# End of attention in a cross-attention and mixture-of-experts kernel: where the shared expert's weights are split, and the order of the last steps

## The chip, the cores and the metric

One core of a Trainium2 chip runs the whole kernel as one program. The metric is the device time of one execution in microseconds; the median of several executions counts.

## What is computed

x is 16 batches of 100 rows of 256; the context is 16 batches of 361 rows of 192. A cross-attention with 16 heads of 64 is followed by a feed-forward layer with a shared expert and one of 7 routed experts per row.

```python
x = x + xattn(layernorm(x), ctx)        # q = x Wq; k, v = ctx Wkv; softmax(q k / 8) v Wproj + bproj
h = layernorm(x)
shared = (silu(h sw1.T) * (h sw3.T)) sw2.T               # 704 inner columns
logits = clip(h router.T + bias, -50, 50)
p, sel = top 1 of sigmoid(logits)
switched = p * expert[sel](h)                            # 7 experts of the shared one's form
x = x + 0.5 / (0.5 + p) * shared + switched / (0.5 + p)
```

## The kernel before

All matmuls of full precision are made of three products of halves: a tensor is rounded (the _hi part, by a copy on ScalarE or GpSimd) and the rest (the _lo part) is a subtraction, mostly on VectorE.

**Attention.** There are 16 batches of 8 pairs of heads: 128 steps, n = 0 to 127, plus 3 more in which the pipeline drains. One Python function step(it, u) per engine writes one step; u counts the 16 steps of an iteration (two batches), g = u % 8, b is the batch. Iterations 1 to 6 are a hardware loop, the first and the last are written out, and in the last u runs from 0 to 18; after(it, u) adds work behind a step of the last iteration. In a step TensorE computes, in this order: scores of pair n (L648, it waits for the exp of pair n - 1), in odd steps the product of probabilities and V (pv, L664) of two pairs, in even ones the output projection (L676), the transposes of the probabilities of pair n - 1 (L686), at g = 0 the router product (L632), a part of V (L581, g = 1 to 6), at g = 7 the transposes of the normalised x (L626), and q and K of pair n + 2 (L560, L568, L573). VectorE takes the maximum of the scores (nmax, L1133), subtracts for kT_lo (L1105), inverts the row sums once the exp is done (rinv, L1138), copies the transposed probabilities (pT, L1149), subtracts for o_lo (L1153), and does the pieces of the layer norm of x1, the result of attention: sum at g = 2 (L1159), statistics, normalisation at g = 6 (L1086), and the addition of the router's bias (take_logits, L1125). ScalarE does the exp (L915), and copies V, K, q and o_hi out of PSUM. GpSimd multiplies the probabilities with rinv (L484), splits q, adds the projection's bias to x (L497) and takes the power for rstd (L505, L510). Each engine executes its own instructions in order; only semaphores tie them.

**Memory.** The weights of K and V are in w_raw, w_hi and w_lo, K ahead of V. The shared expert's weights (w_sh, 2 x 1408 columns for gate and up, 1536 for down) are loaded over w_raw early in attention, and their split overwrites w_hi and w_lo (w_hi_row, w_lo_row), so no part may be written before the last matmul that reads what lies there. PSUM has 8 banks: scores in 0 and 1, transposes in 2 and 3, o in 4, projection in 5, K and q in 6, V in 7, which the transposes of x and the logits also use.

**End of attention, before.** round_shared (ScalarE, L898) and rest_of_shared (VectorE, L1212) split the shared weights in three pieces, in steps 126, 127 and 128. split_x (L952, L1217) splits the first 400 rows of x behind u = 10. choose (L1255 to L1262) chooses the experts of batches 0 to 13 behind u = 12. The shared expert works in 4 chunks of 400 rows. A chunk has 6 up blocks (shared_up, L750, 12 matmuls of 400 columns, the last block 6), each followed by silu (L961), the product with the other half (mult_h, L1225), h_hi (L967) and h_lo (L1231), and then 4 down products (shared_down, L785), which need all h_lo. Blocks 0 and 1 of the first chunk are in the drained steps 128 and 129, block 2 behind them, then the transposes of x1 of batch 15, block 3, the router product of batch 15, blocks 4 and 5. weigh (L1268 to L1276) turns the logits of 14 batches into weights. When x1 of batch 15 is summed, the first experts are loaded over what attention used (L383).

## Time and profile before

| | |
|---|---|
| median of 3 runs | 855.51 us (855.22 to 855.84) |
| the profiled execution | 856.86 us, span 855.1 us |
| TensorE matmuls | 814.9 us busy, 95% |
| VectorE | 477.9 us, 56% |
| ScalarE | 423.4 us, 50% |
| GpSimd | 443.9 us, 52% |
| mean granted clock of TensorE | 0.972 |
| chain that ended last | TensorE 83%, VectorE 8%, ScalarE 4%, DMA 2% |

The span runs from the first to the last instruction; the profiled time has 1.8 us around it. A granted clock of 1.00 is 2.4 GHz, 0.50 is 1.2 GHz; a mean between them is a mixture of both. Attention fills the span from about 20 to 614 us, the up blocks of the shared expert run until 710 us, its last down products behind them, then the routed tiles. In a timeline a row is an instruction, or several merged; the number in square brackets is how long its engine stood idle ahead of it, and which instruction ended that. In the list of waits the releaser is the one that the wait ended with.

### The profile page before, as it was taken

The page shows a single profiled execution, that of the slowest core. Times are in us where ns is not written, and L with a number is a line of the kernel's source. Part 1 is how long each engine was busy: PE and PEld are TensorE (multiplying, and loading weights), DVE is VectorE, ACT ScalarE, POOL GpSimd, SP SyncE. Part 2 cuts the span into 40 slices and gives each one's busy share as a digit, 9 for nine tenths or more (in the row PEclk, how much of TensorE's full clock was granted, in tenths as well). Part 3 has the DMA queues.
Part 4 walks back from the last instruction along what each step waited for, and adds up shares of the span by engine and source line. Part 5 has one row for each costly group of instructions (what it writes and reads, how often), then busy time and mean ns, then how long its engine had stood idle before and what let it go on. Part 6 is the DMA issues. An engine that isn't in the chain of part 4 may idle for free.

```text
span 855.1 us, 17922 instructions
## 1 busy us (share of the span) xinstructions
PE 814.9 (95%) x6366; PEld 689.2 (81%) x6367; DVE 477.9 (56%) x1022; ACT 423.4 (50%) x1173; POOL 443.9 (52%) x533
## 2 busy tenths in 40 slices
PE   7899999999999999999999999999789998999994
PEld 5688888888888888888888888887688887788873
DVE  4485656655565655656556565556665453555552
ACT  4454545555554554555555455555452233466551
POOL 1457566565665656656565656654300710566663
PEclk9699999999999999999999999999889999899998
DMA  8810000000000000000000000000070311922111
GB/s 284 268 49 19 2 19 2 18 0 17 17 0 17 0 17 17 0 17 0 17 17 0 17 0 0 2 1 2 1 313 21 87 48 59 401 36 35 29 19 17
DMA packets 18520, 40.38 MB, mean 47 GB/s; under 512 B 2380, under 2 KB 13908, under 8 KB 17460
## 3 DMA queue, kind: packets, MB, share of 16 engines
q1 hardware_dynamic: 14946, 36.03, 12.4%
q0 software_dynamic: 3184, 3.30, 2.3%
q10 hardware_dynamic: 354, 0.58, 0.3%
q8 instruction: 22, 0.36, 0.2%
q14 instruction: 14, 0.11, 0.0%
HBM read 32.06 MB, written 8.16 MB: 47 GB/s over the span
## 4 chain that ended last, share of the span: by engine, by line
PE 83%; DVE 8%; ACT 4%; DMA 2%; issue 1%; POOL 1%; SPq 0%; POOLq 0%; DVEq 0%; ACTq 0%
PE ps L568 10%; PE ps L686 10%; PE ps L581 10%; PE ps L664 8%; PE ps L648 7%; PE ps L560 7%; PE ps L830 7%; PE ps L676 6%; PE ps L841 4%; PE ps L785 4%; PE ps L587 4%; PE ps L750 4%; DVE nmax L1133 1%; ACT probs L915 1%; PE ps L573 1%
## 5 line engine op out<-in xcount | busy, mean ns | idle before, releaser
L484 POOL TENSOR_TENSOR probs<-probs,rinv 100x722 f32<-100x722 f32 x128 | 178.2, 1392 | 141.6 <-DVE rinv L1138 141.6
L1133 DVE TENSOR_REDUCE nmax<-ps 100x2 f32<-100x722 f32 x128 | 116.1, 907 | 123.1 <-PE ps L648 122.9
L915 ACT ACTIVATE probs<-ps,nmax 100x361 f32<-100x361 f32 x256 | 142.3, 564 | 62.7 <-DVE nmax L1133 62.6
L884 ACT ACTIVATE v_sb<-ps 121x512 f32<-121x512 f32 x96 | 57.3, 598 | 182.2 <-PE ps L587 182.2
L686 PE MATMUL ps<-ident,probs 100*121 100x100 f32 x768 | 106.9, 275 | 0.9 <-POOL probs L484 0.9
L686 PEld LDWEIGHTS ps<-ident,probs 100*121 100x121 f32 x768 | 92.5, 186 | 9.6 <-POOL probs L484 1.2
L1149 DVE COPY pT<-ps 121x600 f32<-121x600 f32 x128 | 98.1, 766 | 0.5 <-PE ps L686 0.5
L469 POOL TENSOR_TENSOR q_hi<-q_raw,one 128x100 fp32r<-128x100 f32 x128 | 45.8, 358 | 100.3 <-ACT q_raw L879 100.2
L560 PEld LDWEIGHTS ps<-xnT,wq_sb 128*128 128x128 f32 x512 | 74.9, 193 | 17.3 <-DVE kT_lo L1105 7.0
L532 POOL TENSOR_TENSOR w_up_lo<-w_ex,w_up_hi 128x1408 fp32r<-128x1408 f32 x16 | 52.9, 3308 | 63.7 <-DMA out<-x_sb 30.4
L560 PE MATMUL ps<-xnT,wq_sb 128*128 (+1 forms) x512 | 78.3, 276 | 6.0 <-DVE kT_lo L1105 4.4
L664 PEld LDWEIGHTS ps<-pT,v_sb 121*64 121x64 f32 x1536 | 68.6, 138 | 16.7 <-issue 16.2
L664 PE MATMUL ps<-pT,v_sb 121*64 121x100 f32 x1536 | 81.1, 255 | 0.1
L1138 DVE RECIPROCAL rinv<-rsum 100x2 f32<-100x2 f32 x128 | 21.3, 166 | 106.6 <-ACT probs L915 106.6
L876 ACT ACTIVATE kT_hi<-ps 128x362 fp32r<-128x362 f32 x128 | 60.0, 469 | 38.2 <-PE ps L573 37.1
L1105 DVE TENSOR_TENSOR kT_lo<-ps,kT_hi 128x362 fp32r<-128x362 f32 x128 | 67.1, 524 | 3.2 <-ACT q_raw L879 3.1
L648 PE MATMUL ps<-kT_hi,q_lo 64*100 64x362 f32 x256 | 55.5, 339 | 1.2 <-ACT probs L915 1.2
L471 POOL TENSOR_TENSOR q_lo<-q_raw,q_hi 128x100 fp32r<-128x100 f32 x128 | 51.3, 401 | 10.1
L573 PE MATMUL ps<-yb_ll,w_hi 64*128 64x362 f32 x128 | 55.4, 436 | 0.0
L568 PE MATMUL ps<-ya_hi,w_hi 128*128 128x362 f32 x128 | 53.0, 414 | 0.0
L648 PE MATMUL ps<-kT_lo,q_hi 64*100 64x362 f32 x256 | 52.7, 326 | 0.0
L648 PE MATMUL ps<-kT_hi,q_hi 64*100 64x362 f32 x256 | 52.3, 323 | 0.0
(173 smaller groups left out, 1951.2 us busy)
## 6 DMA issues: line engine op xcount, KB each, us to landing
w_ex<-experts SPq DMA_DIRECT2D x7, 2176.0 KB, 13.8
y_raw<-ylay SPq DMA_DIRECT2D x15, 364.0 KB, 3.1
xs_dram<-zeros SPq DMA_DIRECT2D x1, 2838.0 KB, 18.8
w_sh<-experts SPq DMA_DIRECT2D x1, 2176.0 KB, 9.3
xs<-xs_dram SPq DMA_DIRECT2D x16, 129.0 KB, 2.1
out<-x_sb SPq DMA_DIRECT2D x4, 400.0 KB
x_sb<-x SPq DMA_DIRECT2D x3, 400.0 KB
w_sh<-wkv SPq DMA_DIRECT2D x2, 512.0 KB, 8.2
```

The source lines that it names most:

```text
L484: pool.tensor_tensor(probs[:, buf, :, 0:LKV], probs[:, buf, :, 0:LKV], rinv[:, buf, :].unsqueeze(2).broadcast_to([LQ, 2, LKV]), ALU.mult). ...
L560: last = pe.matmul(acc[:, Q_AT:Q_AT + LQ], wq_sb[:, k, cols], xnT[:, k, bass.ds(b * LQ, LQ)], start=k == 0, stop=k == CC - 1)
L568: pe.matmul(acc[:, 0:LKE], w[:, 0, a, cols], y[:, par, 0:LKE], start=i == 0, stop=False)
L573: return pe.matmul(acc[:, 0:LKE], w_hi[rows, 0, 1, cols], yb_ll[rows, par, 0:LKE], start=False, stop=True)
L581: pe.matmul(acc[:KT, :], y[:, par, rows], w[:, 1, a, cols], start=m == 0, stop=False)
L648: last = pe.matmul(ps_s[:LQ, h, 0:LKE], qq[rows, buf, :], kk[rows, buf, :], start=m == 0, stop=m == 2)
L664: last = pe.matmul(ps_o[64 * h:64 * h + 64, i * LQ:(i + 1) * LQ], v_sb[:, j, cols], pT[:, i, j, h, :], start=j == 0, stop=j == NKT - 1)
L686: last = pe.transpose(ps_t[:KT, h, j * LQ:(j + 1) * LQ], probs[:, 1 - buf, h, j * KT:(j + 1) * KT], ident[:LQ, :LQ])
L915: last = act.activation(probs[:, buf, h, 0:LKV], ps_s[:LQ, h, 0:LKV], ACT.Exp, bias=nmax[:, buf, h:h + 1], scale=1.0, accum_out=rsum[:, bu ...
L1105: dve.tensor_tensor(kT_lo[:, g % 2, :], acc[:, 0:LKE], kT_hi[:, g % 2, :].bitcast(F32), ALU.subtract).then_inc(kq_lo_ready, 1)
L1133: dve.tensor_reduce(nmax[:, buf, :], ps_s[:LQ, :, 0:LKV], AX.X, ALU.max, negate=True).then_inc(nmax_ready, 1)
L1149: dve.tensor_copy(pT[:, 1 - buf, :, :, :].rearrange("p j h q -> p h j q"), ps_t[:KT, :, 0:NKT * LQ].rearrange("p h (j q) -> p h j q", j=NK ...
```

## The change

- V's weights lie in front of K's in w_raw, w_hi and w_lo (VALUE = 0, KEY = 1), and the host lays them so. The array of the shared expert is laid by blocks: for each block of 128 its gate columns and beside them its up columns.
- The shared weights are split in four pieces: the columns of block 0, of blocks 1 and 2, of blocks 3 to 5 (each of both k halves: 512, 1024 and 1280 columns), and the down weights (1536). ScalarE rounds them in steps 124, 125, 127 and 128, VectorE takes the rest in steps 125, 127, 128 and behind step 129, the first three between kT_lo and rinv.
- split_x moves to step 116 (ScalarE) and 117 (VectorE); choose is cut in two, largest in step 121 and choose in step 123, both between kT_lo and rinv; the exp of the largest logits to step 124.
- Up block 0 of the first chunk goes behind step 127, into banks 6 and 7, block 1 behind step 128, block 2 behind step 129, block 3 behind step 130, blocks 4 and 5 behind x1 of batch 15. gate_bank gives the banks.
- x1 of batch 14 is normalised behind o_lo of step 127 in place of step 126; its transposes and its router product come behind steps 129 and 130. The router product of batch 15 comes behind block 4 in place of block 3.

The diff, cut to this (indices of K and V elsewhere only change their name):

```diff
@@ -58,7 +58,8 @@
 EARLY = 3
 WITH_WEIGHTS = E - 2
 KNOWN = B - 2
-WS_AT = (0, W13, CC * W13, WROW)
+WS_AT = (0, 256, 768, W13)
+VALUE, KEY = 0, 1
 SKIP = 8192.0
...
@@ -333,6 +334,16 @@
                 return b, g + 1
             return (b + 1, g - 5) if 5 <= g < 7 else (b, None)
+        def shared_part(row, i):
+
+            if i == len(WS_AT) - 1:
+                return row[:, CC * W13:WROW]
+            return row[:, 0:CC * W13].rearrange("p (k n) -> p k n", k=CC)[:, :, WS_AT[i]:WS_AT[i + 1]]
+
+        def gate_bank(c, m):
+
+            return (6, 0, 2, 0, 2, 6)[m] if static(c) and c == 0 else 2 * (m % 2)
+
         def pairs_left(it, u, ahead):
...
             x_in = x.rearrange("b q c -> q b c")
-            sp.dma_start(w_raw[:, 0, :, 0:K_FIRST], wkv[:, 0, :, 0:K_FIRST]).then_inc(ld_wk[0], 16)
+            sp.dma_start(w_raw[:, KEY, :, 0:K_FIRST], wkv[:, KEY, :, 0:K_FIRST]).then_inc(ld_wk[0], 16)
             sp.dma_start(wq_sb[:, :, 0:K_FIRST], wq_in[:, :, 0:K_FIRST]).then_inc(ld_wq[0], 16)
             sp.dma_start(ident[:], eye).then_inc(ld_id, 16)
-            sp.dma_start(w_raw[:, 1, :, 0:512], wkv[:, 1, :, 0:512]).then_inc(ld_wv[0], 16)
-            sp.dma_start(w_raw[:, 0, :, K_FIRST:HD], wkv[:, 0, :, K_FIRST:HD]).then_inc(ld_wk[1], 16)
...
@@ -685,10 +696,10 @@
                         for j in range(NKT):
                             last = pe.transpose(ps_t[:KT, h, j * LQ:(j + 1) * LQ], probs[:, 1 - buf, h, j * KT:(j + 1) * KT], ident[:LQ, :LQ])
                     last.then_inc(pT_in_psum, 1)
-                if g == 0 and not (static(b) and b < 2):
+                if g == 0 and not (static(b) and (b < 2 or b == B)):
                     pe.wait_ge(xnT_ready, b + 2)
-                    if static(b) and b == B:
+                    if static(b) and b == 2:
                         pe.wait_ge(ld_router, 48)
                     route()
                 vb, vi = v_unit(b, g)
...
                         pe.wait_ge(y_split, b + 2)
                     pe.wait_ge(v_ready, VU * vb + vi)
                     project_v(vi, vpar, ps_v)
-                if g == PAIRS - 1 and steps_left(it, u):
+                if g == PAIRS - 1 and not (static(b) and b + 1 >= B):
                     pe.wait_ge(v_ready, VU * (b + 1) + (0 if static(b) and b + 1 >= B else 2))
                     if not (static(b) and b + 2 >= B):
...
                     pe.wait_ge(h_raw_ready, i - 1)
-                bank = 2 * (m % 2)
+                bank = gate_bank(c, m)
                 for side in range(1 if m == IC - 1 else 2):
...
@@ -752,25 +763,33 @@
             def after(it, u):
+                if u == PER - 1:
+                    pe.wait_ge(v_ready, VU * B)
+                    pe.wait_ge(wsh_ready, 1)
+                    shared_up(0, 0)
                 if u == PER:
-                    pe.wait_ge(wsh_ready, CC)
-                    shared_up(0, 0)
+                    pe.wait_ge(wsh_ready, 2)
+                    shared_up(0, 1)
                 if u == PER + 1:
-                    shared_up(0, 1)
+                    pe.wait_ge(h_raw_ready, 1)
+                    pe.wait_ge(x1n_ready, B - 1)
+                    transpose_x(1).then_inc(xt_ready, 1)
+                    shared_up(0, 2)
             each_step(pe, step, after)
-            shared_up(0, 2)
-
+            pe.wait_ge(xnT_ready, B + 2)
+            route()
+            pe.wait_ge(wsh_ready, 3)
+            shared_up(0, 3)
             pe.wait_ge(logit_ready, B - 1)
             pe.wait_ge(x1n_ready, B)
             transpose_x(1).then_inc(xt_ready, 1)
-            shared_up(0, 3)
+            shared_up(0, 4)
             pe.wait_ge(xnT_ready, B + 3)
             route()
-            shared_up(0, 4)
             shared_up(0, 5)
-            pe.wait_ge(wsh_ready, CC + 1)
+            pe.wait_ge(wsh_ready, 4)
             def shared_down(c):
...
@@ -918,6 +937,8 @@
                     act.wait_ge(pv_ready, groups_before(it, u, 1))
                     act.activation(o_hi[:].rearrange("p i q -> p (i q)"), ps_o[:, 0:2 * LQ], ACT.Copy).then_inc(o_hi_ready, 1)
+                if static(it) and n == STEPS - 3:
+                    round_shared(1)
                 vb, vi = v_unit(b, g)
                 if vi is not None and steps_left(it, u) and not (static(vb) and vb >= B):
                     v_copy(VU * vb + vi + 1, vi)
@@ -926,16 +947,16 @@
                 if static(it) and n == 0:
                     act.wait_ge(ld_wv[1], 16)
-                    w_round(1, slice(512, HD))
+                    w_round(VALUE, slice(512, HD))
                 if static(it) and 1 <= n < 3:
                     groups = slice(4 * n - 4, 4 * n)
                     act.wait_ge(ld_wp, 16)
                     act.activation(wp_hi[:, groups], wp_raw[:, groups], ACT.Copy).then_inc(wp_hi_ready, 1)
-                if static(it) and STEPS - AHEAD <= n < STEPS - AHEAD + CC + 1:
-
-                    round_shared(n - (STEPS - AHEAD))
-                if g == PAIRS - 1 and steps_left(it, u):
+                if static(it) and n == STEPS - 4:
+
+                    round_shared(0)
+                if g == PAIRS - 1 and not (static(b) and b + 1 >= B):
                     if not (static(b) and b == 0):
...
                     act.wait_ge(h_raw_ready, i)
-                act.activation(silu_c[:rows], ps[:rows, 2 * (m % 2), 0:CHN], ACT.Silu).then_inc(silu_ready, 1)
+                act.activation(silu_c[:rows], ps[:rows, gate_bank(c, m), 0:CHN], ACT.Silu).then_inc(silu_ready, 1)
             def round_h(c, m):
...
-                if u == PER - AHEAD - 4:
+                if u == 4:
                     split_x(0)
-                if u == PER - AHEAD:
+                if u == PER - 4:
                     prob_of_logits(1, 0, KNOWN)
+                if u == PER - 1:
+                    round_shared(2)
+                if u == PER:
+                    silu_of(0, 0)
+                    round_h(0, 0)
+                    round_shared(3)
+                    silu_of(0, 1)
+                if u == PER + 1:
+                    round_h(0, 1)
+                    take_x1n(B - 2)
+                    silu_of(0, 2)
+                    round_h(0, 2)
+
+            def take_x1n(b):
+
+                act.wait_ge(x1n_ready, b + 1)
+                act.activation(xr[:, b, 0:C], xn[:, 1, :], ACT.Copy).then_inc(xr_ready, 1)
+                act.wait_ge(xt_ready, b + 4)
+                copy_xT(1, b).then_inc(xnT_ready, 1)
             each_step(act, step, after)
-            silu_of(0, 0)
-            round_h(0, 0)
-            silu_of(0, 1)
-            round_h(0, 1)
-            silu_of(0, 2)
-            act.wait_ge(x1n_ready, B)
-            act.activation(xr[:, B - 1, 0:C], xn[:, 1, :], ACT.Copy).then_inc(xr_ready, 1)
-            act.wait_ge(xt_ready, B + 3)
-            copy_xT(1, B - 1).then_inc(xnT_ready, 1)
-            round_h(0, 2)
-            for m in range(3, IC):
+            silu_of(0, 3)
+            round_h(0, 3)
+            take_x1n(B - 1)
+            for m in range(4, IC):
                 silu_of(0, m)
                 round_h(0, m)
...
@@ -1133,6 +1166,8 @@
                     dve.tensor_reduce(nmax[:, buf, :], ps_s[:LQ, :, 0:LKV], AX.X, ALU.max, negate=True).then_inc(nmax_ready, 1)
                 if past(n, 0) and pairs_left(it, u, AHEAD - 1):
                     kq_lo(n + AHEAD, u + 1)
+                if static(it) and it > 0:
+                    meanwhile(u)
                 if steps_left(it, u):
                     dve.wait_ge(exp_done, n + 1)
                     dve.reciprocal(rinv[:, buf, :], rsum[:, buf, :]).then_inc(rinv_ready, 1)
@@ -1163,11 +1198,8 @@
                         x1_moments()
                     if g == 5:
                         x1_variance(bo)
-                if static(it) and STEPS - AHEAD <= n < STEPS - AHEAD + CC + 1:
-
-                    rest_of_shared(n - (STEPS - AHEAD))
                 if static(it) and n == 0:
-                    w_rest(3, 1, slice(512, HD))
+                    w_rest(3, VALUE, slice(512, HD))
                 if static(it) and it == 0 and 1 <= u < 3:
                     groups = slice(4 * u - 4, 4 * u)
...
@@ -1188,7 +1220,7 @@
                     variance(2)
                 if static(it) and it == 0 and u == 13:
                     dve.wait_ge(ld_router, 48)
-                if g == 6 and steps_left(it, u):
+                if g == 6 and not (static(b) and b + 1 >= B):
                     if static(b) and b == 0:
                         dve.wait_ge(rstd_ready, 2)
@@ -1202,14 +1234,13 @@
                         dve.wait_ge(xt_ready, b + 2)
                         dve.wait_ge(xnT_ready, b + 2)
                         normalise(bo, 1, x1n_ready)
-                if g == 0 and not (static(b) and b < 2):
+                if g == 0 and not (static(b) and (b < 2 or b == B)):
                     take_logits(b - 2)
             def rest_of_shared(i):
-                cols = slice(WS_AT[i], WS_AT[i + 1])
                 dve.wait_ge(wsh_hi_ready, i + 1)
-                dve.tensor_tensor(w_lo_row[:, cols], w_sh[:, cols], w_hi_row[:, cols].bitcast(F32), ALU.subtract).then_inc(wsh_ready, 1)
+                dve.tensor_tensor(shared_part(w_lo_row, i), shared_part(w_sh, i), shared_part(w_hi_row, i).bitcast(F32), ALU.subtract).then_inc(wsh_ready, 1)
             def split_x(c):
...
@@ -1245,21 +1277,24 @@
             lmax, ex, kmax, dmax, prob, tw, cs, pos_f = (small[:, i, :] for i in range(8))
             desc = const_slice(cst, "desc")
-            def choose(lo, hi):
-
-                def over_e(v):
-                    return v[:, lo:hi].unsqueeze(2).broadcast_to([LQ, hi - lo, E])
-
-                here = desc.unsqueeze(1).broadcast_to([LQ, hi - lo, E])
...
+
                 dve.wait_ge(logit_ready, hi)
                 link(dve.tensor_scalar(logit[:, lo:hi], logit[:, lo:hi], 50.0, -50.0, ALU.min, ALU.max))
                 link(dve.tensor_reduce(lmax[:, lo:hi], logit[:, lo:hi], AX.X, ALU.max))
                 dve.tensor_scalar(kmax[:, lo:hi], lmax[:, lo:hi], SATURATED, None, ALU.min).then_inc(lmax_ready, 1)
                 link(dve.tensor_scalar(key[:, lo:hi], logit[:, lo:hi], SATURATED, None, ALU.min))
-                link(dve.tensor_tensor(tmp[:, lo:hi], key[:, lo:hi], over_e(kmax), ALU.is_equal))
+
+            def choose(lo, hi):
+
+                here = desc.unsqueeze(1).broadcast_to([LQ, hi - lo, E])
+                link(dve.tensor_tensor(tmp[:, lo:hi], key[:, lo:hi], over_e(kmax, lo, hi), ALU.is_equal))
                 link(dve.tensor_tensor(tmp[:, lo:hi], tmp[:, lo:hi], here, ALU.mult))
                 link(dve.tensor_reduce(dmax[:, lo:hi], tmp[:, lo:hi], AX.X, ALU.max))
-                dve.tensor_tensor(onehot[:, lo:hi], here, over_e(dmax), ALU.is_equal).then_inc(onehot_ready, 1)
+                dve.tensor_tensor(onehot[:, lo:hi], here, over_e(dmax, lo, hi), ALU.is_equal).then_inc(onehot_ready, 1)
             def weigh(i, lo, hi):
...
+            def meanwhile(u):
+
+                if u == 5:
+                    split_x(0)
+                if u == PAIRS + 1:
+                    largest(0, KNOWN)
+                if u == PAIRS + 3:
+                    choose(0, KNOWN)
+                if u == PER - 3:
+                    rest_of_shared(0)
+                if u == PER - 1:
+                    rest_of_shared(1)
+                if u == PER:
+                    rest_of_shared(2)
+
+            def normalise_x1(b):
+
+                dve.wait_ge(rstd_ready, b + 4)
+                dve.wait_ge(xt_ready, b + 3)
+                dve.wait_ge(xnT_ready, b + 3)
+                normalise(b, 1, x1n_ready)
+
+            last_b = B - 1
+
             def after(it, u):
-                if u == PER - AHEAD - 4:
-                    split_x(0)
-                if u == PER - AHEAD - 2:
-                    choose(0, KNOWN)
+                if u == PER - 1:
+                    normalise_x1(last_b - 1)
+                if u == PER:
+                    mult_h(0, 0)
+                    rest_of_h(0, 0)
                 if u == PER + 1:
-                    mult_h(0, 0)
+                    mult_h(0, 1)
+                    rest_of_shared(3)
+                    rest_of_h(0, 1)
+                    mult_h(0, 2)
             each_step(dve, step, after)
-            last_b = B - 1
             dve.wait_ge(x1_ready, B)
             x1_stats(last_b)
             dve.wait_ge(stats1, B)
             x1_moments()
             x1_variance(last_b)
-            rest_of_h(0, 0)
-            mult_h(0, 1)
-            dve.wait_ge(rstd_ready, B + 3)
-            dve.wait_ge(xt_ready, B + 2)
-            dve.wait_ge(xnT_ready, B + 2)
-            normalise(last_b, 1, x1n_ready)
-            rest_of_h(0, 1)
-            shared_h(0, 2)
+            take_logits(last_b - 1)
+            rest_of_h(0, 2)
+            normalise_x1(last_b)
             shared_h(0, 3)
             take_logits(last_b)
             weigh(1, 0, KNOWN)
@@ -1315,6 +1372,7 @@
                 dve.wait_ge(down_ready, b + 1)
                 dve.scalar_tensor_tensor(row_of(b), ps[:LQ, 4 + j % 2, 0:C], cs[:, bass.ds(b, 1)], row_of(b), ALU.mult, ALU.add).then_inc(xacc_ready, 1)
+            largest(KNOWN, B)
             choose(KNOWN, B)
             shared_acc(0, 0)
             split_x(1)
@@ -1434,9 +1492,10 @@
             each_tile(dve, routed, used)
-def lay_expert(w1, w2, w3):
-
-    up = np.concatenate([w1[:IM], w3[:IM], w1[IM:], w3[IM:]]).T
+def lay_expert(w1, w2, w3, together=IM):
+
+    full = [w[i:i + together] for i in range(0, IM, together) for w in (w1, w3)]
+    up = np.concatenate(full + [w1[IM:], w3[IM:]]).T
     down = np.zeros((IC * 128, C), w2.dtype)
     down[:I] = w2.T
```

## Rows read from the trace of the kernel before

**Rows 1.** Page, part 2: busy tenths of TensorE and its granted clock, 40 slices.
```profile
PE   7899999999999999999999999999789998999994
...
PEclk9699999999999999999999999999889999899998
```

**Rows 2.** Waits of TensorE, 587 to 650: engine line <- releaser: us, times, longest.
```profile
PE ps L676 <- DVE o_lo L1153: 2.7, 1, 2.7
PE ps L785 <- DVE h_lo L1231: 2.0, 2, 1.2
PE ps L626 <- DVE hT L1086: 1.7, 2, 1.0
PE ps L560 <- DVE kT_lo L1105: 1.4, 2, 0.8
```

**Rows 3.** Windows: us, busy (x) of PE PEld DVE ACT POOL, clock, DMA, GB/s.
```profile
608.00:614.00 6.00, 2.97 (x17) 2.81 (x18) 3.85 (x7) 4.83 (x10) 1.39 (x1) 0.82 0.01 3
614.00:620.00 6.00, 6.00 (x40) 5.38 (x40) 2.38 (x3) 0.14 (x1) 0.00 (x0) 0.61 0.00 0
...
637.00:643.00 6.00, 6.00 (x28) 5.46 (x29) 3.49 (x14) 1.90 (x2) 0.00 (x0) 0.53 0.58 250
```

**Rows 4.** Timeline of TensorE: start us, us, engine, line, operation, shapes, idle.
```profile
559.27 0.39 PE L648 MATMUL ps<-kT_hi,q_lo 64*100 64x362 f32 x2
...
564.22 0.38 PE L648 MATMUL ps<-kT_hi,q_lo 64*100 64x362 f32 x2
...
586.09 0.38 PE L648 MATMUL ps<-kT_hi,q_lo 64*100 64x362 f32 x2
...
592.13 0.37 PE L648 MATMUL ps<-kT_hi,q_lo 64*100 64x362 f32 x2
...
604.32 0.41 PE L648 MATMUL ps<-kT_hi,q_lo 64*100 64x362 f32 x2 [0.75 <-ACT probs L915]
...
606.38 0.88 PE L686 MATMUL ps<-ident,probs 100*121 100x100 f32 x6
...
623.88 0.53 PE L750 MATMUL ps<-x_hi,w_lo 128*128 128x400 f32 x2
...
624.24 0.53 PE L750 MATMUL ps<-x_lo,w_hi 128*128 128x400 f32 x2
```

**Rows 5.** Timeline of VectorE, 562 to 636 us.
```profile
562.19 0.17 DVE L1138 RECIPROCAL rinv<-rsum 100x2 f32<-100x2 f32 x1 [0.82 <-ACT probs L915]
...
588.23 0.99 DVE L1217 TENSOR_TENSOR x_lo<-xnT,x_hi 128x800 fp32r<-128x800 f32 x1 [2.52 <-ACT x_hi L952]
...
595.91 0.84 DVE L1255 TENSOR_SCALAR logit<-logit 100x98 f32<-100x98 f32 x1
...
605.57 1.84 DVE L1212 TENSOR_TENSOR w_lo<-w_sh,w_hi 128x1408 fp32r<-128x1408 f32 x1 [0.43 <-ACT w_hi L898]
...
614.56 1.75 DVE L1212 TENSOR_TENSOR w_lo<-w_sh,w_hi 128x1536 fp32r<-128x1536 f32 x1
...
622.94 0.42 DVE L1159 TENSOR_TENSOR x_sb<-x_sb,ps 100x256 f32<-100x256 f32 x1 [0.32 <-PE ps L676]
...
632.43 0.56 DVE L1225 TENSOR_TENSOR h_raw<-silu_c,ps 128x400 f32<-128x400 f32 x1
...
635.38 0.57 DVE L1231 TENSOR_TENSOR h_lo<-h_raw,h_hi 64x400 fp32r<-64x400 f32 x1 [0.60 <-ACT h_hi L967]
```

**Rows 6.** Timeline of ScalarE, 604 to 621 us.
```profile
604.16 1.38 ACT L898 ACTIVATE w_hi<-w_sh 128x1408 fp32r<-128x1408 f32 x1
...
620.21 1.28 ACT L961 ACT_TABLE_LOAD   x1
```

**Rows 7.** Timeline of GpSimd, 624 to 625 us.
```profile
624.37 0.81 POOL L510 TENSOR_TENSOR rstd<-rstd,expo 100x1 f32<-100x1 f32 x1 [12.51 <-DVE rstd L1121]
```

**Rows 8.** Lines 497 and 1086: ns min/median/max, first and last start us, forms.
```profile
L497 POOL TENSOR_TENSOR x_sb<-x_sb,bp_sb x16: 735/784/2104, 59.2 to 605.9; 100x256 f32 x12, 100x256 f32<-100x256 f32 x4
...
L1086 DVE TENSOR_SCALAR hT<-x_sb,mv,rstd x32: 403/828/1025, 11.9 to 625.2; 100x256 f32 x24, 100x256 f32<-100x256 f32 x8
```

38 lines of the change are left out of this document (22 added, 16 removed).

## Prediction

> **What bounds the kernel now.** I read the page first. TensorE is busy for 95% of the span, and the two places where its line in the slices dips and its granted clock falls are the start and the slices around 600 to 640 us [rows 1]. So a change at the end of attention is worth what TensorE stands idle there or runs at the lower clock. The list of TensorE's waits from 587 to 650 us gives the idle part: 2.7 us for o_lo, 2.0 us in two waits for h_lo, 1.7 us in two for the normalised x1, 1.4 us in two for kT_lo [rows 2], and 0.75 us for the exp of the last step but one [rows 4]; 8.5 us in all. The windows give the clock part: the mean granted clock is 0.82 from 608 to 614 us, 0.61 from 614 to 620, and 0.53 from 637 to 643, with TensorE busy all 6 us of the last two slow windows, so about half of what it does at the lower level is lost [rows 3]. In full steps of attention TensorE has no such wait; there its own work is the bound.
>
> **Steps 116 to 126.** I number steps 0 to 127; 123 begins at 586.09 and 124 at 592.13, 6.04 us apart, where the same pair of steps one batch earlier is 4.95 us apart (559.27 to 564.22) [rows 4]. The difference of 1.1 us is VectorE's subtraction for x_lo: it waited 2.5 us for ScalarE's x_hi at the end of step 122 and stood ahead of nmax and kT_lo of step 123, for which TensorE then waited [rows 5]. The change moves x_hi to the end of step 116 and x_lo into step 117, behind kT_lo, where VectorE idles 0.82 us for the exp [rows 5]. The 0.99 us then cost 0.2 us there. x_hi, 800 columns, is 0.8 us by ScalarE's rate [rows 6] and delays one exp by some 0.5 us; TensorE needs that exp two microseconds later: nothing. The 1.1 us comes back. The choice of experts for 14 batches (eight small operations) stood ahead of nmax of step 125 from 595.9 us on, the first alone 0.84 us [rows 5], and caused the second kT_lo wait; with the restart TensorE lost 0.8 us there. In halves in the idle slots of steps 121 and 123 it costs at most 0.3 us of rinv each, with more than 1 us to spare before TensorE transposes. So step 126 begins 1.9 us earlier. Rounding of the shared weights starts now in step 124: a two-run piece of 512 columns, then 1024 in step 125. I take ScalarE by proportion from 1408 columns in 1.38 us (0.5 and 1.0 us) [rows 6], VectorE from 800 columns in 0.99 and 1536 in 1.75 us, so about 0.17 us and 1.03 ns a column (0.70, 1.22, and 1.49 us for 1280) [rows 5]. The first piece delays the exp of step 125 by 0.3 us, the second the last k and q by 0.5 us, and either is needed 0.5 us later or more: hidden; without that cover they cost these 0.3 and 0.5 us. The step from 126 to 127 stays 3.16 us, since nothing fills the 0.75 us wait for exp [rows 4]. Step 127 starts at 604.32 - 1.9 = 602.4 us. The V weights in front of K change addresses alone and no size: zero at the start of the kernel. They let the first blocks be rounded while K of the last pairs is still in use.
>
> **Steps 127 to 129, where most of the gain is.** Before, TensorE ended the transposes of step 127 at about 607.2 us, waited 1.0 us for x1 of batch 14, and 2.7 us more for o_lo [rows 2, 4]. VectorE was the reason: 1.84 us of w_lo and the normalisation ahead of nmax of step 127 [rows 5]. After that stall came the low clock. In the new order nothing stands ahead of that nmax. TensorE: scores at 602.4, pv and transposes until 605.2, then the first up block, 12 matmuls at 0.183 us (two took 0.36 us, start to start, from 623.88 to 624.24) [rows 4], 2.2 us, until 607.4; all that it needs (block 0's parts, x_lo) was done before 599. VectorE meanwhile: nmax until 604.3, w_lo of block 1 in the exp's time until 605.5, rinv, pT, o_lo until 606.7, normalisation of batch 14, w_lo of block 2 from 607.2 to 608.7. So o_lo is there before the projection of step 128 wants it. Projection and transposes run until 608.9, the second up block until 611.1, pv of step 129 until 612.3, two transposes of x1 and the third block until 614.8, the projection until 615.6. ScalarE loads the silu table (1.28 us, [rows 6]) from 607.2 to 608.5, before the first block's result is taken; that is hidden as well.
>
> **From there VectorE sets the end.** Its order is now o_lo (613.1 to 613.5, behind silu of block 1 and o_hi on ScalarE), product 1 until 614.0, w_lo of the down weights 1.75 us until 615.7, h_lo 1 until 616.3, product 2 until 616.9, and only then x1 of batch 15. From its addition to the normalisation it took 622.94 to 625.2, with 0.81 us of that on GpSimd [rows 5, 7], so 616.9 becomes 619.6 at its end. TensorE has done block 3 at 618.1 and waits 1.6 us, where it waited 0.6. Queued behind this wait are block 4, the last router product, block 5 and the down products. Block 4 ends at 622.1, the logits at 622.5, block 5 at 623.6. The logits of batch 15 now come behind block 4, so 14 batches' weighting (1.8 us) begins at 622.7 and the product of block 4 at 624.65. Before, it began at 632.43, and the last h_lo ended at 635.95 [rows 5]; the same 3.5 us lead to 628.2. That is the sum: 635.95 - 628.2 = 7.8 us. As terms of TensorE: 1.9 from the steps to 126; 3.7 of stall; 3.4 of clock (0.82 and 0.61 as means of two windows of 6 us are 2.2 + 4.7 = 6.9 us at 1.2 GHz in place of 2.4, half lost [rows 3]); some 0.6 that I put down to restarts around the stalls; together 9.6; less 1.0 for the longer x1 wait and 0.8 for the down products' waits (2.8 in place of 2.0). Bounds: 0 and 1.75 us for the x1 wait's growth (all of the down weights' w_lo ahead of it), 0 and 1.7 us for the other (the whole weighting moved behind block 4). Everything behind, the experts' loads behind x1, scatter and routed tiles, follows in the same order and moves along; the loads start 6 us earlier and were not waited for.
>
> **Port.** GpSimd's addition of the bias took 2.10 us beside the long w_lo, against a median of 0.78 us, and the normalisation has a median of 0.83 us against 0.40 us at best [rows 8]. Now w_lo of block 1 meets that same addition, and may delay rinv or the probabilities of step 127 by 0.5 us; the transposes want them at 608.2, and by my order they are there at 607.6. I take nothing, with 0 and 0.8 us as ends. The Trainium skill (SBUF — State Buffer, Who interferes with whom) says that a VectorE operation with two SBUF inputs and a GpSimd one exclude each other for a whole instruction. By that rule the 2.10 us are waiting, not slow work, and the pair above costs one instruction's wait; the sum stays.
>
> **The rivals.** (A) The clock does not fall behind the down products' first waits. Before, it had fallen by 637 us, after waits of 0.8 and 1.2 us [rows 2, 3]. The new waits there are a little longer (from 625.0 to 626.4 and from 626.8 to 628.2), which speaks for a fall and for my forecast. But it may come while TensorE still waits, or not at all: 1.4 to 3.4 us more gain, 844.3 us at the end. The Trainium skill (TensorE: Matmul & The Clock Gate, Why this matters for your kernels) calls only idle gaps harmful that are longer than any of these. By that rule the time would be 844.3; the rows of before, where a clock fell behind shorter gaps [rows 2, 3], speak against it, and I give it little. (B) The clock falls at the longer x1 wait too, or a stall near 127 brings back the first slow stretch. For it: 1.6 us of waiting is more than either wait that preceded that fall. Against it: TensorE is busy in all but 0.7 us of the 15 us ahead. Price: block 4, router and block 5 take 3.5 us more of which 1 us is absorbed, or the 3.4 us above: 850.9. (C) Not what it says: the first block waits for its weights or for x_lo, and only the 1.9 us and part of the rest come: some 852. (D) Slower: VectorE becomes the bound by the port. If each of the three w_lo pieces and two h_lo between 603 and 619 us took double, as the normalisation does beside GpSimd [rows 8], that is 4.5 + 1.1 = 5.6 us more, and the stalls would bring back 3.4 us of low clock: 9.0 us, 1.2 above the gain: 856.7. It decides from 4.4 us of extra on VectorE's chain, if the clock falls too. Against it: GpSimd idled 12.5 us ahead of its 0.81 us operation at 624.37, so for most of that time there is nobody to share with [rows 7].
>
> **How the numbers follow.** The profiled execution took 856.86 us with a span of 855.1; the median of the runs is 855.51, 1.35 lower. The span goes to 847.3, the profiled time to 849.1, the median to 855.51 - 7.8 = 847.7. Chances: forecast 0.60, A 0.16, B 0.17, C 0.04, D 0.03. The clock line has one more dip, in the slice from 727 us [rows 1]; it may come or go with the shift, some 2 us either way, inside the range. The range of 844.3 to 850.9 takes in A, B and the bounds. What a measurement can tell from no change is 0.2%, 1.7 us: 853.8 to 857.2. Only a bad C or D reach it: faster 0.95, same 0.03, slower 0.02.
>
> **What would show it.** Right: step 127 near 602.4, the first up block within 0.2 us of the transposes of that step, no o_lo wait, full clock from 604 to 618, a wait of about 1.6 us at the x1 transposes of batch 15, the last h_lo of chunk 0 near 628.2, a low clock behind it. Wrong: kT_lo waits that stay, a wait of TensorE ahead of the projection of step 128, a clock below 0.9 in 604 to 622.

## The result and the profile after

The changed kernel takes 846.62 us (median of 4 runs, 844.65 to 847.27), the kernel before 855.47 beside it: the ratio is 0.9892, with a 95% interval of 0.9877 to 0.9906. That is 8.9 us less where 7.8 were forecast. The profiled execution took 844.65 us, the lowest of the four, with a span of 842.9 and a mean granted clock of 0.984. Of the page, TensorE's busy tenths and its clock in the 40 slices (to be held against [rows 1]):

```profile
PE   7799999999999999999999999999988997999994
...
PEclk8999999999999999999999999999999999899998
```

The dip in the clock at 600 to 640 us is gone; the one at about 720 us (slices of 21 us, the 35th) has stayed. The waits of TensorE from 575 to 640 us (us in total, times, longest), against [rows 2]:

```profile
PE ps L804 <- DVE h_lo L1263: 2.2, 2, 1.2
PE ps L637 <- DVE hT L1119: 1.0, 1, 1.0
PE ps L659 <- ACT probs L934: 0.7, 1, 0.7
```

No wait for kT_lo, none for o_lo, one for the normalised x1 in place of two; the two for h_lo have stayed. The windows (clock behind the busy times) answer to [rows 3]:

```profile
604.00:618.00 14.00, 13.02 (x100) 12.30 (x99) 11.20 (x22) 8.48 (x16) 2.76 (x3) 1.00 0.13 35
...
622.00:628.00 6.00, 3.75 (x29) 3.14 (x28) 4.46 (x18) 4.00 (x7) 0.00 (x0) 1.00 1.01 429
628.00:634.00 6.00, 6.00 (x46) 5.07 (x44) 3.00 (x12) 0.99 (x1) 0.00 (x0) 1.00 0.77 326
```

The clock is full in all of them, behind the waits for h_lo too. TensorE and VectorE in order of time, to be read against [rows 4, 5]; the times of this execution lie 1.33 us earlier from the start on, since step 15 begins at 98.17 us here and at 99.50 before:

```profile
98.17 0.41 PE L659 MATMUL ps<-kT_hi,q_lo 64*100 64x362 f32 x1
...
601.10 0.41 PE L659 MATMUL ps<-kT_hi,q_lo 64*100 64x362 f32 x2 [0.74 <-ACT probs L934]
...
603.82 0.61 PE L761 MATMUL ps<-x_hi,w_lo 128*128 128x400 f32 x2
...
606.09 0.28 PE L687 MATMUL ps<-wp_hi,o_lo 128*100 128x256 f32 x1
...
617.75 0.36 PE L637 MATMUL ps<-ident,hT 100*128 100x100 f32 x2 [0.98 <-DVE hT L1119]
...
624.29 0.36 PE L804 MATMUL ps<-w_hi,h_lo 128*100 128x256 f32 x1 [1.07 <-DVE h_lo L1263]
...
626.06 0.36 PE L804 MATMUL ps<-w_hi,h_lo 64*100 64x256 f32 x1 [1.18 <-DVE h_lo L1263]
```

```profile
99.50 0.41 PE L648 MATMUL ps<-kT_hi,q_lo 64*100 64x362 f32 x1
```

```profile
596.20 0.80 DVE L1243 TENSOR_TENSOR w_lo<-w_sh,w_hi 128x512 fp32r<-128x512 f32 x1
...
602.72 1.22 DVE L1243 TENSOR_TENSOR w_lo<-w_sh,w_hi 128x1024 fp32r<-128x1024 f32 x1
...
604.82 0.36 DVE L1188 TENSOR_TENSOR o_lo<-ps,o_hi 128x200 fp32r<-128x200 f32 x1
...
605.95 1.48 DVE L1243 TENSOR_TENSOR w_lo<-w_sh,w_hi 128x1280 fp32r<-128x1280 f32 x1
...
611.46 0.37 DVE L1188 TENSOR_TENSOR o_lo<-ps,o_hi 128x200 fp32r<-128x200 f32 x1 [1.41 <-ACT o_hi L939]
...
612.22 1.75 DVE L1243 TENSOR_TENSOR w_lo<-w_sh,w_hi 128x1536 fp32r<-128x1536 f32 x1
...
614.38 0.56 DVE L1257 TENSOR_TENSOR h_raw<-silu_c,ps 128x400 f32<-128x400 f32 x1
...
617.19 0.41 DVE L1119 TENSOR_SCALAR hT<-x_sb,mv,rstd 100x256 f32<-100x256 f32 x1 [0.44 <-POOL rstd L521]
...
622.49 0.57 DVE L1257 TENSOR_TENSOR h_raw<-silu_c,ps 128x400 f32<-128x400 f32 x1
...
625.44 0.57 DVE L1263 TENSOR_TENSOR h_lo<-h_raw,h_hi 64x400 fp32r<-64x400 f32 x1 [0.60 <-ACT h_hi L988]
```

Step 127 begins at 601.10, and block 0 follows the transposes at 603.82 without a gap; o_lo ends at 605.2 and is taken at 606.09. VectorE has one row behind the other from 602.7 to 607.4, w_lo of block 1 inside the exp's time. The wait for x1 of batch 15 is 0.98 us, the last h_lo is taken at 626.06. GpSimd's addition of the bias and ScalarE's table load, against [rows 6, 8]:

```profile
602.67 1.86 POOL L508 TENSOR_TENSOR x_sb<-x_sb,bp_sb 100x256 f32<-100x256 f32 x1
```

```profile
605.44 1.28 ACT L982 ACT_TABLE_LOAD   x1
```

**Three marks for all kernels.** The medians of two kernels that differ by a microsecond or two overlap, so I compare the traces by three marks inside them: the start of step 15 (99.50 before, 98.17 after), the first matmul that takes the last h_lo of chunk 0 (636.0 and 626.06, "the last h_lo" from here on), and the count of tokens ("the count"), the first matmul behind the down products of chunk 0 (line 793, after 812):

```profile
646.74 0.63 PE L793 MATMUL ps<-onehot,cst 100*100 100x112 f32 x4
```

```profile
633.96 0.63 PE L812 MATMUL ps<-onehot,cst 100*100 100x112 f32 x4
```

From step 15 to the last h_lo: 536.50 before, 527.89 after, 8.61 us less. From there to the count: 10.74 and 7.90, 2.84 less; the work between the two is the same, only the clock is not. Up to step 15: 1.33 less, and behind the count 0.58 more (208.33 and 208.91). The four make the 12.2 us between the two spans. In the first part the two kernels run the same instructions, with K and V at other addresses; the last one holds low stretches of the clock that differ from profile to profile. The medians, 8.9 us apart, average over such parts. The profiled execution of the kernel before is slower than each of the four beside its median, that of the changed kernel the fastest of its four, so the two traces differ by more than the medians do.

| kernel | median us | ratio to before beside it (95%) | step 15 | to last h_lo | to the count |
|---|---|---|---|---|---|
| before | 855.5 | | 99.50 | 536.50 | 10.74 |
| after | 846.6 | 0.9892 (0.9877 to 0.9906) | 98.17 | 527.89 | 7.90 |
| e1_slots_undone | 849.1 | 0.9929 (0.9905 to 0.9953) | 99.25 | 529.78 | 9.41 |
| e2_slots_alone | 852.2 | 0.9957 (0.9940 to 0.9974) | 100.23 | 534.34 | 7.91 |
| e3_before_filled | 852.2 | 0.9960 (0.9945 to 0.9975) | 100.18 | 533.73 | 10.73 |
| e4_block0_later | 847.4 | 0.9903 (0.9882 to 0.9925) | 100.06 | 529.23 | 7.90 |
| e5_x1_in_126 | 845.7 | 0.9874 (0.9855 to 0.9894) | 99.23 | 528.11 | 7.90 |
| e6_weigh_first | 844.1 | 0.9852 (0.9837 to 0.9867) | 99.35 | 526.41 | 7.91 |
| e7_down_early | 846.2 | 0.9881 (0.9864 to 0.9898) | 97.73 | 527.59 | 7.90 |
| e8_reordered | 843.4 | 0.9840 (0.9826 to 0.9854) | 100.49 | 524.98 | 7.91 |
| e9_after_again | 845.3 | 0.9894 (0.9878 to 0.9909) | 99.25 | 527.89 | 7.90 |
| e10_waits_filled | 845.5 | 0.9891 (0.9875 to 0.9906) | 100.32 | 527.90 | 7.90 |
| e11_reordered_again | 843.3 | 0.9866 (0.9851 to 0.9881) | 98.81 | 524.97 | 7.91 |
| e12_wlo_in_slot | 850.3 | 0.9943 (0.9926 to 0.9961) | 99.17 | 531.82 | 9.38 |

The kernel before had medians of 855.8 beside e1 to e4, 857.2 beside e5 to e8, 855.0 beside e9 to e11, 855.3 beside e12. The column to the last h_lo is the sharpest: it repeats to 0.01 us for one kernel (after and e9; e8 and e11). A difference of a tenth or more in it comes from the edit, or from a low clock ahead of the mark; differences of 0.2 to 1.5 us in the medians alone do not separate the kernels.

### The profile page after: what moved, and what is told of

It is laid out like the page before. It is cut to its first block, busy times and chain, and to the rows that moved or that the text cites. A ratio compares the mean times of both kernels' runs of the same rounds, so it can differ in the third digit from the quotient of the medians.

```text
span 842.9 us, 17925 instructions
## 1 busy us (share of the span) xinstructions
PE 806.1 (96%) x6366; PEld 682.6 (81%) x6367; DVE 477.1 (57%) x1023; ACT 423.0 (50%) x1174; POOL 443.7 (53%) x533
## 4 chain that ended last, share of the span: by engine, by line
PE 84%; DVE 7%; ACT 3%; issue 2%; DMA 2%; POOL 1%; SPq 0%; POOLq 0%; DVEq 0%; ACTq 0%
PE ps L697 10%; PE ps L592 10%; PE ps L579 10%; PE ps L675 8%; PE ps L659 8%; PE ps L849 7%; PE ps L571 7%; PE ps L687 6%; PE ps L860 4%; PE ps L804 4%; PE ps L598 4%; PE ps L761 3%; PE ps L584 1%; PE ps L868 1%; DVE nmax L1166 1%
```

## The experiments

**e1_slots_undone.** The changed kernel with split_x and choose at their old places.

```diff
-                if u == 4:                      # ScalarE
+                if u == PER - AHEAD - 4:
                     split_x(0)
-                if u == PER - 4:
+                if u == PER - AHEAD:
                     prob_of_logits(1, 0, KNOWN)
...
-                if u == 5:                      # VectorE, between kT_lo and rinv
-                    split_x(0)
-                if u == PAIRS + 1:
-                    largest(0, KNOWN)
-                if u == PAIRS + 3:
-                    choose(0, KNOWN)
...
+                if u == PER - AHEAD - 4:        # VectorE, behind the step
+                    split_x(0)
+                if u == PER - AHEAD - 2:
+                    largest(0, KNOWN)
+                    choose(0, KNOWN)
```

> The changed kernel with one part undone: x_hi and x_lo behind step 122, and both halves of choose behind step 124, as before. Theory (the sum by terms): TensorE gets back the two waits for kT_lo, 1.1 and 0.8 us, and nothing of it is absorbed later; 846.6 + 1.9 = 848.5 us, two kT_lo waits of 0.8 and 0.6 us in the list. Rival (VectorE sets the end behind step 129, so a late start of step 126 is absorbed in part): under 847.6.

Measured: 849.1 us. In the trace the way to the last h_lo is 1.89 us longer than in the changed kernel (529.78 against 527.89), the sum of 1.1 and 0.8 to a tenth. So the 1.9 us are real and nothing behind step 129 absorbs them. The median is 2.5 us over that of after; this profile also shows a low clock for part of the way to the count (9.41 us against 7.90), which the slots don't explain:

```profile
628.00:634.00 6.00, 4.97 (x25) 4.38 (x26) 4.83 (x21) 3.91 (x5) 0.00 (x0) 0.72 1.01 435
```

**e2_slots_alone.** The kernel before with only this part changed, the mirror of e1 (the same lines on the other kernel, choose cut in two).

> The kernel before with this part alone: x_hi in step 116, x_lo in step 117 between kT_lo and rinv, largest in step 121, choose in step 123. Theory: 855.5 - 1.9 = 853.6 us, no kT_lo wait, the stalls of 1.0 and 2.7 us and the low clock behind them as before, only earlier. Rival (the slots are not free: rinv late, a transpose waits): 854.5 or more, with a wait for the probabilities in steps 117 to 124.

Measured: 852.2 us, a gain of 3.7 us (2.2 to 5.1) where the theory had 1.9. The two stalls stand as before, with a low clock in the window around them and none in the later one:

```profile
603.16 0.41 PE L648 MATMUL ps<-kT_hi,q_lo 64*100 64x362 f32 x2 [0.75 <-ACT probs L915]
...
607.13 0.36 PE L626 MATMUL ps<-ident,hT 100*128 100x100 f32 x2 [1.04 <-DVE hT L1086]
610.24 0.53 PE L676 MATMUL ps<-wp_hi,o_lo 128*100 128x256 f32 x1 [2.75 <-DVE o_lo L1155]
```

```profile
606.00:616.00 10.00, 6.22 (x27) 5.94 (x27) 7.08 (x10) 4.83 (x10) 2.23 (x2) 0.68 0.01 2
630.00:640.00 10.00, 8.03 (x58) 6.79 (x56) 7.42 (x30) 5.02 (x8) 0.00 (x0) 1.00 0.93 396
```

Step 127 begins 502.93 us behind step 15, in the kernel before 504.82: 1.89 us, as the theory has it, and no other wait is new, so the slots are free. To the last h_lo it is 2.16 us. The rest is clock: 7.91 us to the count in place of 10.74. The place of the slots' gain is shown; how much of the other 1.8 us of the median the change of slots brings about is not.

**e3_before_filled.** The kernel before with the wait for o_lo filled by work that nobody reads.

```diff
+                if u == PER - 1:
+                    pe.wait_ge(x_split, 1)
+                    for i in range(13):
+                        pe.matmul(ps[:, 6, 0:CHN], x_hi[:, 0, 0:128], x_hi[:, 1, :], start=True, stop=True)
                 if u == PER:
```

> The kernel before with 13 matmuls of 400 columns that nobody reads, behind the transposes of x1 in step 127, into PSUM bank 6; they take 13 x 0.183 = 2.4 us of the 2.7 us in which TensorE waits for o_lo. No work is taken away. Theory (the stall cost time twice, by waiting and by the clock that fell behind it): the low clock at 612 to 618 us is gone, 855.5 - 3.4 = 852.1 us. Rival (the clock was not set by that stall, or the gain is absorbed by later waits): 855.5, or 854 if half is absorbed.

Measured: 852.2 us, 3.6 us less with more work. The wait is down to 0.38 us, and the windows behind it have the full clock where [rows 3] had 0.82 and 0.61:

```profile
612.09 0.36 PE L676 MATMUL ps<-wp_hi,o_lo 128*100 128x256 f32 x1 [0.38 <-DVE o_lo L1157]
```

```profile
612.00:620.00 8.00, 7.75 (x65) 7.25 (x66) 4.50 (x7) 4.64 (x8) 0.55 (x1) 1.00 0.00 0
630.00:640.00 10.00, 8.03 (x40) 6.76 (x39) 6.96 (x27) 4.99 (x7) 0.00 (x0) 0.68 0.85 364
```

The way to the last h_lo is 2.77 us shorter; block 0 then waited 0.16 us for its w_lo, which accounts for part of the difference to 3.4. The wait of 1.0 us for x1 ahead of the stall was left as it was, and no low clock followed. So the idle stretch of 2.7 us, behind that one, cost its own length and again 2.8 to 2.9 us by the clock. The last window shows that the second low stretch, behind the waits for h_lo, was there as in [rows 3].

**e4_block0_later.** The changed kernel with block 0 behind step 128.

```diff
-                if u == PER - 1:
+                if u == PER:
                     pe.wait_ge(v_ready, VU * B)
                     pe.wait_ge(wsh_ready, 1)
                     shared_up(0, 0)
-                if u == PER:
                     pe.wait_ge(wsh_ready, 2)
```

> The changed kernel with up block 0 behind step 128, ahead of block 1, in place of behind step 127. Theory (o_lo of step 127 is there 1.1 us behind the transposes, and block 0 fills this): TensorE waits 1.1 us for o_lo, everything behind is 1.1 us later, 847.7 us. Rival 1 (the wait brings the low clock back): 1.1 + 3.4, 851 us. Rival 2 (VectorE sets the end, and the wait for x1 of batch 15 of 1.0 us absorbs it): 846.6 us.

Measured: 847.4 us, and in the trace 1.34 us more to the last h_lo. The wait is the one expected, 1.18 us, and the clock stays full behind it:

```profile
607.12 0.36 PE L687 MATMUL ps<-wp_hi,o_lo 128*100 128x256 f32 x1 [1.18 <-DVE o_lo L1187]
```

Rival 1, the low clock, did not come. So of the 8.6 us in the trace, the first up block in step 127 is worth 1.3; the medians, 0.8 us apart, are too close to tell this. The wait for x1 of batch 15 absorbed 0.08 us of it (0.90 in place of 0.98), not all, as rival 2 has it.

**e5_x1_in_126.** The changed kernel with x1 of batch 14 normalised in step 126.

```diff
+                if static(it) and n == STEPS - 2:
+                    normalise_x1(last_b - 1)
                 if g == 0 and not (static(b) and (b < 2 or b == B)):
                     take_logits(b - 2)
...
             def after(it, u):
-                if u == PER - 1:
-                    normalise_x1(last_b - 1)
```

> The changed kernel with x1 of batch 14 normalised in step 126 again, ahead of nmax of step 127; all else as changed. Theory (block 0 behind step 127 gives o_lo 1.1 us of slack, and only the 1.84 us of w_lo together with the normalisation made the old stall): nmax, o_lo and w_lo of block 1 some 0.4 to 0.9 us later, TensorE does not wait for o_lo: 846.6 us, the later place of x1 of batch 14 is worth nothing. Rival (VectorE's order behind step 127 sets the end): its 0.4 to 0.9 us show, 847.0 to 847.5.

Measured: a ratio of 0.9874, of after 0.9892, intervals that overlap; in the trace 0.22 us more to the last h_lo. The list of waits has none for o_lo. VectorE, with 1.06 us to take off each time to compare with after:

```profile
602.90 1.02 DVE L1119 TENSOR_SCALAR hT<-x_sb,mv,rstd 100x256 f32<-100x256 f32 x1
603.85 0.90 DVE L1166 TENSOR_REDUCE nmax<-ps 100x2 f32<-100x722 f32 x1
604.66 1.21 DVE L1245 TENSOR_TENSOR w_lo<-w_sh,w_hi 128x1024 fp32r<-128x1024 f32 x1
...
606.76 0.35 DVE L1188 TENSOR_TENSOR o_lo<-ps,o_hi 128x200 fp32r<-128x200 f32 x1
```

The normalisation takes 1.02 us, nmax of step 127 and o_lo come 0.9 us later, and o_lo ends at 607.1, just as TensorE comes to the projection. The slack that block 0 gives was 0.9 us and is used up. The later x1 of batch 14 is worth 0.2 us, hardly more than nothing.

**e6_weigh_first.** The changed kernel, with two lines of VectorE exchanged.

```diff
-            take_logits(last_b)
             weigh(1, 0, KNOWN)
+            take_logits(last_b)
```

> The changed kernel with the weighting of 14 batches ahead of the logits of batch 15 on VectorE, where it idles 1.4 us for these. Theory (the logits behind block 4 made the waits ahead of the down products): product of block 4 1.3 us earlier, waits for h_lo 0.9 in place of 2.2 us, 846.6 - 1.3 = 845.3 us. Rival (ScalarE's silu and rounding chain sets h_lo): under 0.5 us of gain.

Measured: a ratio of 0.9852, 844.1 us; 1.48 us less to the last h_lo, where the theory had 1.3. One wait for h_lo is left:

```profile
625.76 0.36 PE L804 MATMUL ps<-w_hi,h_lo 64*100 64x256 f32 x1 [1.01 <-DVE h_lo L1263]
```

**e7_down_early.** The down weights rounded in step 126, the rest beside h_hi of block 0.

```diff
+                if static(it) and n == STEPS - 2:   # ScalarE, end of step 126
+                    round_shared(3)
...
-                    round_shared(3)                 # ScalarE, behind round_h(0, 0)
...
-                dve.wait_ge(wsh_hi_ready, i + 1)
+                dve.wait_ge(wsh_hi_ready, i + 1 if i < 2 else 4)
...
                     mult_h(0, 0)
+                    rest_of_shared(3)
                     rest_of_h(0, 0)
...
                     mult_h(0, 1)
-                    rest_of_shared(3)
```

> The changed kernel with the down weights rounded on ScalarE in step 126, where it idles 1.8 us, and their rest on VectorE between product and h_lo of block 0, where it idles 2 us in two parts; so nothing of this stands ahead of x1 of batch 15. Theory (the wait for x1 of batch 15 grew by w_lo of the down weights ahead of it): product 2 is then tied to silu of block 2, so the wait falls from 1.0 to about 0.5 us, and the time by 0.5 us, 846.1. Rival 1 (all 1.75 us come back): no wait, 845.6. Rival 2 (absorbed by the logits and the weighting behind it): 846.6.

Measured: 846.2 us, 0.30 us less to the last h_lo, the wait for x1 0.67 us in place of 0.98:

```profile
617.02 0.36 PE L637 MATMUL ps<-ident,hT 100*128 100x100 f32 x2 [0.67 <-DVE hT L1120]
```

The first theory has the mechanism, at a smaller size: product 2 was already nearly at its bound, the silu of block 2. The w_lo of the down weights ahead of x1 cost 0.3 us, not 1.

**e8_reordered and e11_reordered_again.** The version that the waits point to: e7, and in addition

```diff
+            shared_up(0, 4)                         # TensorE
             pe.wait_ge(logit_ready, B - 1)
             pe.wait_ge(x1n_ready, B)
             transpose_x(1).then_inc(xt_ready, 1)
-            shared_up(0, 4)
+            shared_up(0, 5)
             pe.wait_ge(xnT_ready, B + 3)
             route()
-            shared_up(0, 5)
...
+            silu_of(0, 4)                           # ScalarE
             take_x1n(B - 1)
-            for m in range(4, IC):
-                silu_of(0, m)
-                round_h(0, m)
+            round_h(0, 4)
+            silu_of(0, 5)
+            round_h(0, 5)
...
-            take_logits(last_b)                     # VectorE
-            weigh(1, 0, KNOWN)
             shared_h(0, 4)
             shared_h(0, 5)
+            take_logits(last_b)
+            weigh(1, 0, KNOWN)
...
+            shared_acc(0, 0)
             largest(KNOWN, B)
             choose(KNOWN, B)
-            shared_acc(0, 0)
+            shared_acc(0, 1)
             split_x(1)
             weigh(2, KNOWN, B)
-            for j in range(1, CHB):
+            for j in range(2, CHB):
```

> The version that the readings point to: the down weights' split as in e7_down_early; block 4 ahead of the transposes of x1 of batch 15, so that their wait is covered; the router product of batch 15 behind block 5; the weighting behind the last h_lo, and the first two sums of the down products around the choice for batches 14 and 15. Theory: no wait for x1, one wait for h_lo of 0.6 us in place of three waits of 3.2 us, the down products end 2.5 us earlier and no clock fall between 620 and 640 us: 846.6 - 2.6 = 844.0 us. Rival (VectorE's later choice delays the count and chunk 1): 845.5 or more.

> The reordered version once more, beside the changed kernel on one chip. Theory: 2.5 us lower than the changed kernel beside it, as its last h_lo stood 2.9 us earlier against step 16 than in the first profile of the changed kernel. Rival (the later choice gives part of it back): 1.5 us or less.

Measured: ratios of 0.9840 and 0.9866 to the kernel before, 843.4 and 843.3 us; beside the changed kernel on the same chip (845.3) 2.0 us less, between the theory's 2.5 and the rival's 1.5. To the last h_lo it is 2.91 us less. TensorE's waits from 575 to 640 us, in e11:

```profile
PE ps L659 <- ACT probs L934: 0.7, 1, 0.7
PE ps L804 <- DVE h_lo L1265: 0.4, 1, 0.4
```

Of the 2.9 us about one is missing in the median. The 10 us that begin 15 us behind the count, in chunk 1, have a lower clock than in the changed kernel beside it (e11, then e9; 0.66 and 0.83 over 10 us are 1.7 us more of work lost):

```profile
646.69:656.69 10.00, 8.01 (x37) 6.97 (x38) 4.49 (x12) 2.73 (x4) 6.34 (x6) 0.66 0.19 53
```

```profile
650.04:660.04 10.00, 8.02 (x46) 6.77 (x47) 4.87 (x13) 2.72 (x4) 6.33 (x7) 0.83 0.19 53
```

The same waits of chunk 1 stand in both, and e8 has 0.66 at this place as well. From the count to the end both reordered profiles take 209.2 us, e9 takes 207.7. That fits the missing microsecond, but the cause is not shown: this part varies without an edit to it too (208.9 in the first profile of the changed kernel, 209.9 in e2).

**e9_after_again.** The changed kernel unaltered, for a second profile.

> The changed kernel once more, beside the next two on one chip, for its own profile and times. Theory (the clock fall behind the waits for h_lo comes in some executions and not in others): again some 846.5 us; if its profile has the low clock near 627 us, the down products end 2 to 3.4 us later than in its first profile.

Measured: 845.3 us, and the same marks to 0.01 us (527.89 and 7.90): no low clock behind the waits for h_lo, as the theory allows.

**e10_waits_filled.** The changed kernel with the waits for h_lo filled.

```diff
                         if j == 0 and i % 3 == 0:
+                            if not past(c, 0) and m >= 4:
+                                for k in range(5):
+                                    pe.matmul(ps[:, 0, 0:CHN], w_hi_row[:, 0:128], w_hi_row[:, 0:CHN], start=True, stop=True)
                             pe.wait_ge(h_ready, c * IC + m + 1)
```

> The changed kernel with 5 matmuls of 400 columns (0.9 us) that nobody reads ahead of each of the two waits for h_lo of chunk 0 (1.1 and 1.2 us). No work is taken away. Theory (a fall of the clock behind these waits is left in some executions only): no low clock between 600 and 645 us, the last h_lo at the same place, median at most 1 us lower than the changed kernel beside it. Rival (the fall is frequent and costs 3.4 us each time): median 2 us or more lower.

Measured: 845.5 us against 845.3 beside it: no gain. The waits shrank from 2.2 to 0.4 us in all, the marks did not move (527.90 and 7.90). So in the changed kernel's profiles these waits cost their length and no clock.

**e12_wlo_in_slot.** The kernel before, with one instruction of VectorE moved.

```diff
                     kq_lo(n + AHEAD, u + 1)
+                if static(it) and n == STEPS - 1:
+                    rest_of_shared(0)
                 if steps_left(it, u):
                     dve.wait_ge(exp_done, n + 1)
...
-                if static(it) and STEPS - AHEAD <= n < STEPS - AHEAD + CC + 1:
+                if static(it) and STEPS - AHEAD < n < STEPS - AHEAD + CC + 1:
```

> The kernel before with one piece moved on VectorE: the first w_lo of 1408 columns between nmax and rinv of step 127 in place of behind step 126; layout, pieces and all else as before. Theory (what starved TensorE was this piece ahead of nmax of step 127): o_lo 1.8 us earlier, the two waits of step 127 and 128 fall from 3.8 to 2.0 us; with the clock fall behind them still there 855.0 - 1.8 = 853.2 us, without it 850.5. Rival (the piece only moves, since its 1.63 us are longer than the exp's time, and rinv, pT and o_lo stay late): under 0.6 us of gain.

Measured: 850.3 us, ratio 0.9943: 5.0 us for one instruction. VectorE and TensorE in steps 126 to 128:

```profile
604.72 1.02 DVE L1086 TENSOR_SCALAR hT<-x_sb,mv,rstd 100x256 f32<-100x256 f32 x1
605.66 0.90 DVE L1133 TENSOR_REDUCE nmax<-ps 100x2 f32<-100x722 f32 x1
606.48 1.61 DVE L1214 TENSOR_TENSOR w_lo<-w_sh,w_hi 128x1408 fp32r<-128x1408 f32 x1
...
608.77 0.35 DVE L1155 TENSOR_TENSOR o_lo<-ps,o_hi 128x200 fp32r<-128x200 f32 x1
```

```profile
606.75 0.33 PE L626 MATMUL ps<-ident,hT 100*128 100x100 f32 x2
...
609.17 0.36 PE L676 MATMUL ps<-wp_hi,o_lo 128*100 128x256 f32 x1 [2.09 <-DVE o_lo L1155]
```

```profile
604.00:612.00 8.00, 5.62 (x58) 4.89 (x59) 7.80 (x11) 6.13 (x12) 3.51 (x3) 1.00 0.01 2
612.00:620.00 8.00, 8.00 (x63) 7.40 (x62) 4.45 (x11) 3.06 (x5) 0.63 (x1) 1.00 0.16 34
```

nmax of step 127 and the normalisation of x1 of batch 14 are no longer behind the 1.84 us. The wait of 1.0 us for this x1 is gone, the one for o_lo is 2.1 us in place of 2.7, together 1.7 us less as the theory has it (3.8 to 2.0), and behind it the clock stays full. To the last h_lo it is 4.68 us less: 1.7 of waits, 3.0 of the clock and the restarts. That agrees with the 2.8 to 2.9 us of e3. So more than half of the 8.6 us need neither the new layout nor the pieces.

## Why the prediction was right, and where not

**Right, by the marks** (in brackets the times of after plus 1.33 us, so that they count as in the kernel before). Steps to 126: 1.9 us forecast, 1.89 measured, with e1 and e2 from both sides. Step 127 at 602.4: 601.10 (602.43). Block 0 at 605.2: 603.82 (605.15). o_lo at 606.7: 605.18 (606.5), and TensorE did not wait for it. Projection of step 128 at 607.4: 606.09 (607.42). The stall of 3.7 us: the waits of [rows 2] are gone. The low clock behind it: gone as forecast, and e3 shows that this share was real, though smaller than my 3.4 us (below). The table load (605.44 to 606.72) ended 0.6 us behind block 0, but product 0 stood behind pT until 608.3 anyway: hidden.

**Mis-sized: the wait for x1 of batch 15.** I had 1.6 us, 1.0 more than before; it was 0.98, 0.34 more. I had laid VectorE's operations end to end with their full durations, where in the rows the next begins 0.05 to 0.1 us before the last one ends, and put o_lo of step 129, which waits for ScalarE, at 613.1, which was 611.46 (612.8). e7 confirms how little the order ahead of x1 costs, 0.3 us.

**Mis-sized too: the waits for h_lo and the clock.** The waits for h_lo grew by 0.29 us (from 1.96 to 2.25), not by 0.8. Of the 8.61 us to the last h_lo, 1.89 are the steps to 126 and 3.77 the stall; less 0.34 and 0.29 for the longer waits, 3.58 are left for the clock and the restarts, where I had 3.4 + 0.6 = 4.0. By e3 the clock is 2.8 to 2.9 of it: my 3.4 took half of every microsecond of the low stretch as lost. So the last h_lo is taken at 626.06 (627.4) where I had 628.2: 1.2 us less of waits than forecast, and 0.4 less from the clock, make the 0.8 us between 7.8 and 8.6.

**Wrong: "a low clock behind" the last h_lo.** My forecast kept the low stretch of [rows 3] behind the waits for h_lo, and rival A, that it comes later or not at all, had 0.16. In the changed kernel's two profiles and in e4, e5 and e7, with waits of 1.06 to 1.07 and 1.18 us, it is absent: 7.90 us from the last h_lo to the count, in the kernel before 10.74. In e1, with the same waits, half of it is there (9.41). With the waits of the kernel before, 0.79 and 1.17 us, it is there in full in e3 (10.73), by half in e12 (9.38), and absent in e2 (7.91). So the waits alone don't decide it, and my argument, that longer waits speak for a fall, was wrong: one of six profiles with the longer waits has some of it, three of four with the shorter ones. What decides was not found. The two traces differ by 2.84 us through this, 11.45 us in all up to the count, the medians by 8.9; how much of the 2.84 us belongs to the change is open. This step failed in the same direction as the waits above, and that the median of 846.6 is only 1.1 below the forecast is in part luck. The Trainium skill (TensorE: Matmul & The Clock Gate, Why this matters for your kernels) calls only idle gaps harmful that are longer than any of these. By that rule no fall comes here. After, e2, e4, e5, e7 and e9 agree with it at this place; the kernel before, e1, e3 and e12 do not, nor does the low clock behind the stall of step 127 in the kernel before, whose longest gap was 2.74 us.

**The other rivals.** B did not come: no window between 604 and 634 is below the full clock, although TensorE waited 0.98 us for x1. (Its price of 850.9 was 3.2 us above the forecast, and neither of its terms gives that: 3.5 less 1, or 3.4.) C did not come: block 0 found its weights. D, the port shared by VectorE and GpSimd: the bias' addition was slow again, 1.86 us, and the 512 columns of w_lo beside GpSimd's q_lo took 0.80 us where I had 0.70. In after w_lo of block 1 ended at 603.94 and the addition at 604.53; in the kernel before w_lo ended at 607.41 and the addition at 607.99 ([rows 5, 8] give the starts and durations). It ends 0.58 to 0.59 us behind w_lo both times, however long it had stood. In e12, without w_lo beside it, it took 0.77 us:

```profile
605.55 0.77 POOL L497 TENSOR_TENSOR x_sb<-x_sb,bp_sb 100x256 f32<-100x256 f32 x1
```

The Trainium skill (SBUF — State Buffer, Who interferes with whom) says that a VectorE instruction with two SBUF inputs contends with a GpSimd one that reads SBUF, and that the port they share is an exclusive lock. The two ends agree with that: the addition waited and was not slow. Which of the two had come first these rows don't settle, as in after the addition is recorded 0.05 us ahead of w_lo and still ends behind it. It cost TensorE nothing here, since the probabilities of step 127 came in time.

**What the parts are worth**, in the trace to the last h_lo: the slots of split_x and choose 1.9 us (e1, e2); block 0 in step 127 1.3 (e4); x1 of batch 14 later 0.2 (e5); w_lo out of the way of x1 of batch 14 and nmax, with the low clock behind the stall, 4.7 on the kernel before (e12). These make 8.1 of 8.6; they were measured on different kernels and need not add up. The layout with V in front was not tried by itself; it is what lets blocks be split before the last K is done.

## What to carry to other kernels

In the drained end of a pipeline look for an operation that stands in an in-order queue ahead of the one that the other engines wait for, and put it into the idle time inside the step: one subtraction of 1.8 us moved so gave 5.0 us (3.3 to 6.3), since the stall of TensorE was followed by half clock. Look in the trace for a low clock behind a stall, add what it costs (here 2.8 to 2.9 us behind waits of 1.0 and 2.7), and test this by filling the stall with matmuls that nobody reads. Don't count on such a stretch to stay or to go where the waits are about 1 us: the same waits had it in some profiles and not in others. When a wait at the end grows, look for independent work that is queued behind the awaited value, as the weighting behind the last logits: exchanging two lines (e6) took another 1.5 us from the way to the last h_lo.

## What the runs showed of the hardware that was not expected

The start differs from execution to execution: step 15 began between 97.73 and 100.49 us in these fourteen profiles, with the same instructions up to there, and with the first scores of the kernel at 18.75 to 20.44 us; the granted clock of the first 45 us differs from one to the next (0.81 before, 0.89 after, 0.92 in e7, 0.77 in e10). For a change of a few microseconds a mark inside the trace, counted from a common step, is sharper than a median of 4 to 12 runs: it repeated to 0.01 us, while the runs of one kernel beside each other were spread over 0.6 to 7.7 us.

Waits of 1.0 and 2.7 us in a row were followed by 1.2 GHz in the kernel before and in e2; in e3, with waits of 1.0 and 0.4 us, and in e12, with the one of 2.1 us alone, they were not. These are one or two profiles of each. Behind the waits of about 1 us for h_lo the clock fell in four profiles of ten (the kernel before, e1, e3, e12), and what decides it was not found.
